# Early loads for expert groups three and four, and gathers paced by the score rows of two heads

**Profile.** How to read it: one execution, slowest core, us unless ns; L and a number is a source line. 1 busy time by engine, 2 the same in 40 slices (tenths; PEclk the granted TensorE clock), 3 DMA queues, 4 the chain that set the end, 5 groups by cost and what they waited for, 6 DMA issues and landing times. The chain is left out here.

```text
span 716.2 us, 11182 instructions
## 1 busy us (share of the span) xinstructions
PE 630.2 (88%) x3414; PEld 445.6 (62%) x3414; DVE 535.2 (75%) x791; ACT 417.5 (58%) x869; POOL 252.6 (35%) x195
## 2 busy tenths in 40 slices
PE   3789999999999889978999999997689689988655
PEld 1567777767769855535666666665438678877223
DVE  5873434434544226289999999999999999999998
ACT  1465556555655456766778877884746656665310
POOL 0102222121300035000542544261106866777873
PEclk9999999999999999999999999999799999999799
DMA  8600000000058931022798898899853535553113
GB/s 277 209 5 9 12 12 4 11 11 8 12 178 241 339 93 42 1 70 75 188 215 202 213 236 217 197 232 261 202 117 119 159 114 170 159 150 106 33 44 84
DMA packets 61676, 89.99 MB, mean 126 GB/s; under 512 B 7712, under 2 KB 36256, under 8 KB 61632
## 3 DMA queue, kind: packets, MB, share of 16 engines
q1 hardware_dynamic: 41472, 57.96, 26.1%
q0 software_dynamic: 9408, 26.22, 17.6%
q10 hardware_dynamic: 10752, 5.24, 2.4%
HBM read 54.67 MB, written 14.81 MB: 97 GB/s over the span
## 5 line engine op out<-in xcount | busy, mean ns | idle before, releaser
L1645 DVE TENSOR_REDUCE nmax<-PS 128x1 f32<-128x128 f32 (+7 forms) x128 | 96.2, 752 | 100.6 <-PE PS L1046 100.1
L1074 PE MATMUL PS<-ROOM 128*128 128x512 f32 (+3 forms) x384 | 141.6, 488 | 0.5 <-ACT ROOM L708 0.5
L708 ACT COPY ROOM<-PS 128x512 f32<-128x512 f32 (+1 forms) x192 | 86.0, 484 | 87.7 <-PE PS L1058 86.9
L715 ACT ACTIVATE ROOM<-PS,nmax 128x128 f32<-128x128 f32 (+7 forms) x128 | 95.8, 748 | 33.1 <-DVE nmax L1645 31.4
L1058 PE MATMUL PS<-CST,ROOM 128*128 128x128 f32 x576 | 85.6, 276 | 3.6 <-ACT ROOM L708 3.6
L570 POOL DMA_DIRECT2D ROOM<-ROOM x32 | 28.6, 893 | 168.9 <-DVE ROOM L1744 168.9
L1074 PEld LDWEIGHTS PS<-ROOM 128*128 128x128 f32 x384 | 65.0, 191 | 29.8 <-issue 26.3
L535 POOL DMA_INDIRECT rows_in<-XN,slot x48 | 71.9, 1498 | 27.5 <-DVE slot L1545 14.2
L1043 PE MATMUL PS<-LATER 128*128 128x512 f32 (+2 forms) x192 | 74.7, 499 | 7.6 <-ACT ROOM L715 6.3
L1058 PEld LDWEIGHTS PS<-CST,ROOM 128*128 128x128 f32 x576 | 64.3, 142 | 24.8 <-issue 17.4
L549 POOL TENSOR_TENSOR QL<-ROOM,QH 128x512 fp32r<-128x512 f32 x16 | 20.6, 1287 | 154.3 <-ACT QH L683 154.3
(11 more groups left out here) (182 smaller groups left out, 1212.7 us busy)
## 6 DMA issues: line engine op xcount, KB each, us to landing
ROOM<-bc_rows SPq DMA_DIRECT2D x32, 512.0 KB, 4.5
ROOM<-ROOM POOLq DMA_DIRECT2D x32, 512.0 KB, 6.7
LATER<-in_w SPq DMA_DIRECT2D x48, 256.0 KB, 2.9
ROOM<-in_w SPq DMA_DIRECT2D x32, 321.0 KB, 4.2
rows_in<-zero SPq DMA_DIRECT2D x20, 256.0 KB, 3.3
X<-GA POOLq DMA_DIRECT2D x12, 256.0 KB, 8.3
LATER<-rows_in SPq DMA_DIRECT2D x24, 128.0 KB, 3.1
rows_out<-ROOM ACTq DMA_DIRECT2D x24, 128.0 KB, 2.2
```

Of the source, the lines that this page charges most:

```text
L708: nc.scalar.copy(dst, src).then_inc(s_ed, 1)
L715: nc.scalar.activation(PR[:, s, 0:nk], sc[:, 0:nk], ACT.Exp, bias=nmax[:, i % 4:i % 4 + 1], accum_out=rsum[:, i:i + 1]).then_inc(s_ex, 1)
L1074: r = mm(PS[:, 6, lo:BANK], V[:, j, :], PT[:, 4 * group + j, lo:BANK], start=j == 0, stop=True, skip_group_check=True)
L1645: nc.vector.tensor_reduce(nmax[:, i % 4:i % 4 + 1], sc[:, 0:(i + 1) * P], AX_X, ALU.max, negate=True).then_inc(s_nm, 1)
```

**Old kernel.**

| what | value |
|---|---|
| time, median of 3 runs | 719.18 us (718.21 to 719.49) |
| time of the profiled execution | 718.11 us, span 716.2 us |
| mean granted TensorE clock | 0.974 |
| busy over the span | PE 88%, DVE 75%, ACT 58%, POOL 35% |
| 220 to 230 us | PE busy 10.00 of 10 us, DMA share 0.97 |
| 240 to 250 us | PE busy 7.93 of 10 us, DMA share 1.01 |
| starts of the hidden products (L1217) of the 8 groups | 220.15, 224.62, 228.62, 232.63, 237.35, 242.04, 247.91, 253.81 us |
| starts of the weight transfers (L466) of the 8 groups | 198.47, 203.76, 217.92, 222.74, 227.59, 233.24, 239.11, 244.63 us |
| result of the first group out of PSUM (L1798) | 225.21 + 0.68 us |
| gathers (L541) from a first expert layer | 261.62 to 281.33 us, one every 1.25 us; median 2.6 us to landing over all 32 of the kernel |
| exponentials of the 8 score rows of head 9 (L715) | start at 305.06, 308.69, 311.95, 314.41, 320.09, 321.76, 327.10, 329.09 us |

**Task.**

```python
xn = _layernorm(x, axis=-1)
x = x + _L0_attn_ref(xn, ...) + _L0_ffn_ref(xn, ...)   # attention, 8 heads; 14 experts, top 1
xn = _layernorm(x, axis=-1)
x = x + _L1_attn_ref(xn, ...) + _L1_ffn_ref(xn, ...)   # selective scan, 16 states; 8 experts, top 2

# _L0_ffn_ref: every token through the expert with the largest logit
assignments = jnp.argmax(x @ router_w, axis=-1)
hid = jax.nn.gelu(jnp.einsum('nd,edf->nef', x, w1) + b1, approximate=False)
all_out = jnp.einsum('nef,efd->ned', hid, w2) + b2
sel = jnp.take_along_axis(all_out, assignments[:, None, None], axis=1)[:, 0, :]
moe_out = sel * weights[:, None]
```

**Change tried.** Three things change. The buffers of groups three and four move out of the space of `PT` to a part of `ROOM` that nothing else uses before the second half of attention. The wait for `s_pv` ahead of the third group's loads is gone. Of the gathers of the first half, tiles 3, 5 and 7 wait for rows 1, 2 and 3 of head 8; the gathers of the second half wait for the score rows of head 9: tile 8 for its first row, and so on to tile 14 for its seventh; tile 15 asks for the sixth.

```diff
@@ -166,9 +166,9 @@
         KF = room(92 * KB, [2, BANK])
         PT = room(29 * KB, [12, BANK])
 
-        more_w = room(29 * KB, [4, W_ROW[0]])
-        more_w2 = room(29 * KB + 4 * W_ROW[0], [4, W_ROW[0]])
-        more_x = room(50 * KB, [4, D])
+        more_w = room(96 * KB, [4, W_ROW[0]])
+        more_w2 = room(96 * KB + 4 * W_ROW[0], [4, W_ROW[0]])
+        more_x = room(117 * KB, [4, D])
         more_x2 = room(MOE_END, [4, D])
         mw0 = room(HEAD_END, [8, W_ROW[0]])
         moe_at = MOE_END - 16 * KB
@@ -453,8 +453,6 @@
 
                 def group(p, s, first):
 
-                    if s == 2 and first:
-                        sp.wait_ge(s_pv, 2 * HEADS)
                     if not first:
                         sp.wait_ge(s_mtp[0], p - 3)
                     sp.dma_start(X4[s], xs[0][bass.ds(p * 4 * P, 4 * P), :].rearrange("(i p) d -> p i d", p=P)
@@ -581,6 +579,7 @@
 
             def attention_second():
                 for t in range(TB, NT):
+                    pool.wait_ge(s_ex, 8 * (FIRST - 1) + t - TB + 1 if t < NT - 1 else 8 * (FIRST - 1) + TB - 2)
                     gather(0, 0, t, GA[:, t, :], s_g0[1])
                 heads = 2 * HEADS - FIRST
                 for h in range(heads):
@@ -602,6 +601,8 @@
             for i in range(2):
                 pool.wait_ge(s_mo[0][i], 16 * (QUADS // 2))
             for t in range(TB):
+                if t in (3, 5, 7):
+                    pool.wait_ge(s_ex, 8 * HEADS + t // 2)
                 gather(0, 0, t, GA[:, t, :], s_g0[0])
             attention_second()
```

**Effect.** About level: a run takes 0.35% more time than it did.

The changed kernel takes 721.64 us (median of 12 runs, 720.06 to 724.13), the kernel before, run beside it, 719.18 us (717.5 to 722.26). The ratio is 1.0035, 95% interval 1.0017 to 1.0052: slower by a third of a per cent, where 715.1 us was forecast.

The account below looks back on a forecast made before the run. Work between attention's halves was taken as one chain, paced by loads from the fifth expert group on, with VectorE full at head 9's gathers: 719.2 - 5.1 + 1.0 = 715.1 us, range 713.0 to 718.0.

Parts of the forecast that it names:

- Step 1: Expert stage: loads of groups three and four start earlier, so the last hidden product comes at 248.7 us instead of 253.81, gaining 5.1 us.
- the forecast pace: Expert groups five to eight: TensorE's pace holds at 4.02 us a group, putting the last hidden product at 248.7 us.
- Step 2: Head 9: the last gather lands at 332.2 us while a full VectorE wants it at 331.14, losing 1.0 us.
- the 2.6 us to landing: Head 9: the last gather, issued from about 329.6 us, lands 2.6 us later, at 332.2 us.
- Step 3: Behind the expert stage: everything shifts with its gain, since attention's second half, then VectorE, follow in one chain.
- Step 4: Head 8: the gathers' waits ask for rows that are ready before the gathers' turn, so they cost nothing.
- The other side: Late gathers slow beside the spread of the scan's rows and TensorE's clock falls longer, eating the gain: 721 us.

**Why the prediction was wrong.**

**The main cause.** The change is slower because the last two gathers of expert results are held until the seventh score row of head 9, and the last one lands behind the moment when VectorE wants it, while the early loads, which were to pay for that, brought nothing measurable. The waits ahead of the gathers alone, put into the kernel before, made it slower by a ratio of 1.0039 (1.0021 to 1.0057), 2.6 us, as much as the whole measured loss of the change, 1.0035 (1.0017 to 1.0052). With the gathers of the second half released one row earlier and the rest of the change kept, no loss could be measured (1.0007, 0.9984 to 1.0030, an interval that just overlaps that of the change). With the last two gathers held one row longer and the old loads the ratio was 1.0083 (1.0061 to 1.0105). VectorE's wait for the last gather was 1.30 us in the trace of the change, 1.08 us with the waits alone and 3.65 us one row later; what makes the loss larger than the wait is not settled.

**Step 1, the gain of the early loads, was mis-sized: 5.1 us forecast, 2.6 us measured in the expert stage, from its first hidden product to the first query of head 8.** The third and fourth group's loads moved ahead as forecast. But the forecast let the last four groups' loads follow each other every 4.77 us, the pace at which SyncE had issued groups three and four behind 5.5 us of idle DMA engines (share 0.00 from 211 to 216.5 us) and before any result was stored. Under load the same trace had 5.5 to 5.9 us between the weights of groups five to eight (227.59, 233.24, 239.11, 244.63 us). In the changed kernel their weights started 5.3, 5.8 and 4.9 us apart, TensorE still waited 1.9 us for them, and the last hidden product came 31.1 us after the first instead of 28.5. The DMA engines had a share of 0.92 from 227 to 252 us. They were half idle before that (0.48 from 219 to 227 us), since the fifth group's weights wait for the first group's result; two groups moved ahead leave four behind that wait, which transfers bind. When those four brought only a quarter of their weights, the last hidden product came 249.18 - 220.65 = 28.5 us after the first, exactly the forecast pace. VectorE's waits for the stores of results are not what held the stage: they add up to 7.2 us in the trace of the change and to nothing in two traces of the early loads alone, where the stage took 35.6 us all the same. That loads and stores take from each other is likely, but was not tried apart. By the Trainium skill (DMA: Bandwidth & Descriptors, "Issuing engines are not separate DMA queues") transfers issued by different engines run on the same 16 DMA engines and interleave; no run here separates the loads of SyncE's queue from the stores of ScalarE's.

**Step 2, the loss at the gathers, had the right mechanism and too small a price: 1.0 us forecast, 1.3 us measured as VectorE's wait, 2.6 us in the time with the waits alone.** The last gather was issued at 329.26 us and VectorE went on at 331.95, 2.69 us later, much as the 2.6 us to landing had said. (The row's sum at 328.19 us plus 1.25 us gives 329.4 us for the last issue, not the 329.6 of the forecast; in the changed kernel the first of the two gathers left 0.3 us behind the row's sum, so the figure held.) What was left out is what the wait does behind it. TensorE idled 2.10 us ahead of row 2 of head 10 instead of 0.84, and in the changed kernel four output products then took 3.36 us instead of 1.98 at a lower granted clock; from 331 to 350 us the lag grew by 1.47 us more. When VectorE's wait grew by 2.6 us, from 1.08 to 3.65, the excess over the kernel before grew by 3.8 us by the medians, 3.2 us by the ratios, whose intervals do not part that from 2.6. The low clock right behind the wait is not a sure companion of it, though: with the waits alone it was absent in the trace (1.00 from 330 to 350 us), which fell 1.2 us behind at the gathers and no further until 480 us, and it came in three of five traces that had the early loads and no late gather. That the excess beyond the wait is the clock is therefore seen in the trace of the change (1.47 us) and of the gathers held one row longer (0.6 us), and is not shown for the timed runs.

**Step 3, that all behind the expert stage shifts with it, failed.** The early loads alone cut the stage to 35.6 us from 38.55 in two traces, and 24 timed runs gave ratios of 0.9993 (0.9971 to 1.0016) and 1.0001 (0.9977 to 1.0025), where 2.9 us would be 0.9960. With a quarter of the weights the stage was 5.2 us shorter and the time 3.5 us. So nothing that can be measured of the gain reached the end (up to about 2 us lie within the intervals), and some 1.7 us of the larger one stayed out too. The traces show two places that took time back: output products at the lower clock at about 333 us (3.33 us instead of 1.98), and a wait of VectorE for an accumulating transfer of the scan at 485 us (3.5 and 3.9 us instead of 0.67). The first came in one and not in the other of the two traces of the same kernel. The second stood in both, and took the first trace from 2.1 us ahead of the kernel before to 0.7 us behind it; but it also stood in the trace with the waits alone and the old loads, 3.67 us, and not in that of the change, 0.16 us. Whether the early loads make them more frequent, and so why the gain is lost, stays open, since timed runs leave no such lines and nine traces are too few.

**Step 4, that the three waits in head 8 cost nothing, held:** the eight gathers of the first half were issued every 1.25 us, as before, and VectorE added them without a wait.

**The other side** that was named, gathers that take longer beside the spread of the scan's rows and a further stretch of low clock eating the gain, with 721 us, is close to what came, but in part by luck. Two gathers beside head 9 did take 2.15 and 1.56 us instead of 0.94, but not the last two, which set the end; the stretch of low clock is in the trace of the change and not in that of the waits alone. Being slower had a chance of 0.06. That was too low, since the loss was cut to VectorE's bare wait while the gain was taken whole, from a pace of issue measured where the transfers were least loaded.

One reading of the traces must be guarded against. The spans differ by 4.0 us, of which 2.2 us arise in the first 56 us, where no part of the change acts, with a granted clock of 0.66 instead of 0.91 from 20 to 40 us. The mean clock of the kernel before was 0.974 in its trace and 0.953 to 0.971 in 52 other executions: in its clock that trace was a lucky execution, not a typical one.

**What to carry to other kernels.**

Work paced down to "just in time" must land, not only be issued, before its user wants it: count the rest of the queue plus the time to landing back from the use, and leave the difference as slack, as here one score row earlier does. Moving loads ahead helps only as far as the transfers behind them are not bound by bandwidth; take their pace from the stretch in which the DMA engines are full and results are stored, not from one behind a pause. Where single executions differ by more than the change, align the same instructions of both traces, read the jumps, and let a kernel with one part alone say which jump counts.

**What the runs showed of the hardware.**

The time of the kernel before varies by up to 7 us (716.5 to 723.3 in 35 runs) with unchanged code. A wait of VectorE for one accumulating transfer at 485 us, in code that the experiments leave alone, was 0.16 to 0.67 us in four of nine traces and 3.3 to 3.9 us in five, with nothing between. The nine traces are of eight kernels, and the one that was traced twice had the long wait both times, so whether it changes between executions of one kernel is not shown. GpSimd's scatters just before it took 2.65, 1.69, 0.96 and 2.66 us in the kernel before and 2.65, 2.83, 2.78 and 0.95 us in the first trace of the early loads, and ended about 1.3 us later by the common instructions. The first pattern stands, within 0.02 us, in all four traces with the short wait and the second in all five with the long one; what decides between the two was not tried.

With the weights of four groups cut to a quarter, the six timed runs lay within 1.2 us of each other (715.22 to 716.37 us), while runs of the early loads alone spread over 5.8 us (716.99 to 722.76). Its one trace had the short wait, 0.64 us; that the lighter transfers avoid the longer one is a guess that no run tried.
